# Sixteen of 1290 row gathers issued row by row from SyncE

## The diff under test

In each relational layer eight tiles (92, 165, 238, ... 603) are no longer gathered by GpSimd. SyncE copies their rows, one DMA of 1 KB for each, into two buffers `GS` that lie in the array `ei`. The rows of a tile are spread over the steps from 12 tiles ahead of the row tile before it to 12 tiles ahead of its own; every eight rows SyncE loads eight byte addresses into registers, from `di`, where the indices of these tiles are put (and multiplied by 1024 by VectorE) ahead of the first layer. GpSimd's gathers keep 16 buffers, counted over the tiles that are left to it. TensorE waits for the rows of such a tile at a semaphore of their own.

```diff
@@ -32,6 +32,8 @@
 CH = 500
 NC = 5
 NG = 16
+ROW_TILES = [92 + 73 * j for j in range(8)]
+ROW_LEAD = 12
 NSL = 8
 NSS = 8
 AHEAD = 6
@@ -86,10 +88,24 @@
     return min(NCH, sum(1 + (u % 3 == 0) if u < 40 else 1 - u % 2 for u in range(t + 1 - LAG)))
 
 
+def row_plan():
+
+    plan = {}
+    for j, tile in enumerate(ROW_TILES):
+        lo, hi = (ROW_TILES[j - 1] - ROW_LEAD if j else 2), tile - ROW_LEAD
+        for r in range(128):
+            plan.setdefault(lo + r * (hi - lo) // 128, []).append((j, r))
+    return plan
+
+
 STEPS = apply_plan()
 COUNTS = adjacency_plan()
 GROUPS = [(2 * i, 2 * i + 1) for i in range(9)] + [(18,), (19, 20, 21)]
 LASTG = len(GROUPS) - 1
+ROWS = row_plan()
+
+POOLED = [n for n in range(2 * T) if n % T not in ROW_TILES]
+PLACE = {n: p for p, n in enumerate(POOLED)}
 NU = 2 * NC * LASTG
 HALVES = 6
 D_LOAD = {418 + 6 * q: q for q in range(JB)}
@@ -143,7 +159,7 @@
     e.sem_clear(sem)
 
 
-def program(nc, x, ramp, ramp_col, srcT, dstT, etT, wT, large, small, basis, coeff, bias, W_in, b_in, W_agg, W_self,
+def program(nc, x, ramp, ramp_col, src_rows, srcT, dstT, etT, wT, large, small, basis, coeff, bias, W_in, b_in, W_agg, W_self,
             b_rows, W_out, b_out, out):
     def dram(name, shape, dt=F32):
         return nc.dram_tensor(name, shape, dt, kind="Internal").ap()
@@ -216,6 +232,9 @@
         degb = sb("degb", [128, N], F32)
         rdc = sb("rdc", [128, JB], F32)
         hT = sb("hT", [128, 2, N], F32)
+
+        GS = ei[:, 0:512].bitcast(F32).rearrange("p (s f) -> p s f", f=256)
+        GS8 = ei[:, 0:512].bitcast(U8).rearrange("p (s f) -> p s f", f=4 * D)
         mask = sb("mask", [128, NW], F32)
         df, sf, aq, offf, rowf = lay(hT[:, :, :].rearrange("p k n -> p (k n)"), *[((T,), F32)] * 3, ((NA,), F32), ((NB,), F32))
 
@@ -258,6 +277,7 @@
             sem("s_" + n) for n in ("iota", "prep", "idn", "zero", "chk", "red", "flag"))
 
         s_land = [sem(f"s_land{i}") for i in range(NG)]
+        s_ix, s_at, s_row = sem("s_ix"), sem("s_at"), [sem("s_row0"), sem("s_row1")]
         s_sel, s_sum = sem("s_sel"), sem("s_sum")
 
         s_za = sem("s_za")
@@ -315,10 +335,10 @@
             e.dma_start(bas1, basis[1].rearrange("b (k p) o -> p b k o", p=128)).then_inc(s_bas1, 16)
 
         def rows_of(e, n, table):
-            t = n % T
+            t, slot = n % T, PLACE[n] % NG
             k = edge_rows(t)
-            e.indirect_dma_start(G[0:k, n % NG, :], None, table, bass.IndirectOffsetOnAxis(ap=si[0:k, t:t + 1], axis=0)).then_inc(
-                s_land[n % NG], 16)
+            e.indirect_dma_start(G[0:k, slot, :], None, table, bass.IndirectOffsetOnAxis(ap=si[0:k, t:t + 1], axis=0)).then_inc(
+                s_land[slot], 16)
 
         def pool_setup(e):
             e.wait_ge(s_src, 16)
@@ -397,11 +417,14 @@
             e.wait_ge(s_prep, 40)
             e.tensor_scalar(mask[:, 0:NW - 1], pd1[:, 1:NW], 0.0, None, ALU.is_lt).then_inc(s_mask, 1)
             e.memset(mask[:, NW - 1:NW], 1.0).then_inc(s_mask, 1)
+            e.wait_ge(s_ix, 32)
+            at = di[0:33, 0:len(ROW_TILES) * 64]
+            e.tensor_scalar(at, at, 4 * D, None, ALU.mult).then_inc(s_at, 1)
 
         def pool_fast(e):
-            for n in range(FIRST, 2 * T):
-                if n >= NG:
-                    e.wait_ge(s_sum, n - NG + 1)
+            for p in range(FIRST, len(POOLED)):
+                n = POOLED[p]
+                e.wait_ge(s_sum, POOLED[p - NG] + 1)
                 if n == T:
                     e.wait_ge(s_h1, 16 * NW)
                 rows_of(e, n, x if n < T else H1)
@@ -910,6 +933,10 @@
             e.wait_ge(s_dcv, b + 1)
             e.matmul(bank[6 + c % 2][:, 0:CH], Mr[0:PB, 0, :], Dr[0:PB, b % 5, :], start=(j == 0), stop=(j == JB - 1)).then_inc(s_dpe, 1)
 
+        def row_number(l, t):
+
+            return l * len(ROW_TILES) + ROW_TILES.index(t)
+
         def pe_sums_of(e, l, t):
 
             wg = l * NA + t // TA
@@ -921,9 +948,16 @@
             for c in range(2):
                 for i in range(TA):
                     n, k = l * T + t - TA + 1 + i, edge_rows(t - TA + 1 + i)
-                    if c == 0:
-                        e.wait_ge(s_land[n % NG], 16 * (n // NG + 1))
-                    mm = e.matmul(bank[2 + wg % 3][:, c * 128:(c + 1) * 128], G[0:k, n % NG, c * 128:(c + 1) * 128],
+                    if n in PLACE:
+                        rows = G[0:k, PLACE[n] % NG, c * 128:(c + 1) * 128]
+                        if c == 0:
+                            e.wait_ge(s_land[PLACE[n] % NG], 16 * (PLACE[n] // NG + 1))
+                    else:
+                        q = row_number(l, n - l * T)
+                        rows = GS[:, q % 2, c * 128:(c + 1) * 128]
+                        if c == 0:
+                            e.wait_ge(s_row[q % 2], 16 * 128 * (q // 2 + 1))
+                    mm = e.matmul(bank[2 + wg % 3][:, c * 128:(c + 1) * 128], rows,
                                   S[0:k, n % NSS, :], start=(i == 0), stop=(i == TA - 1))
                     if c == 1:
                         mm.then_inc(s_sum, 1)
@@ -982,9 +1016,40 @@
                 e.wait_ge(s_w1p, 8 * WPE)
             e.dma_start(xw[:, g % 2, :], x[bass.ds(r, 128), :]).then_inc(s_xw[g % 2], 16)
 
+        def sp_indices(e):
+
+            e.dma_start(di[0:1, 0:len(ROW_TILES) * 64], src_rows[0:1, :]).then_inc(s_ix, 16)
+            e.dma_start(di[32:33, 0:len(ROW_TILES) * 64], src_rows[1:2, :]).then_inc(s_ix, 16)
+
+        def bytes_of(table):
+            return table.bitcast(U8).rearrange("(o n) f -> o (n f)", o=1)
+
+        def sp_rows(e, l, t):
+
+            table = bytes_of(x if l == 0 else H1)
+            for j, r in ROWS.get(t, []):
+                q = l * len(ROW_TILES) + j
+                if l == 0 and j + r == 0:
+                    e.wait_ge(s_at, 1)
+                if l == 1 and j + r == 0:
+                    e.wait_ge(s_h1, 16 * NW)
+                if r == 0 and q > 1:
+                    e.wait_ge(s_sum, (q - 2) // len(ROW_TILES) * T + ROW_TILES[(q - 2) % len(ROW_TILES)] + 1)
+                if r % 8 == 0:
+                    half, at = divmod(j * 128 + r, len(ROW_TILES) * 64)
+                    _, regs[:] = nc.values_load_multi_w_load_instructions(
+                        di[32 * half:32 * half + 1, at:at + 8], engines=[mybir.EngineType.SP], min_val=0, max_val=(N - 1) * 4 * D,
+                        skip_runtime_bounds_check_because="indices are numbers of rows of the table")
+                e.dma_start(GS8[r:r + 1, q % 2, :], table[0:1, bass.ds(regs[r % 8], 4 * D)]).then_inc(s_row[q % 2], 16)
+
+        regs = []
+
         def sp_layer(e, l):
+            if l == 0:
+                sp_indices(e)
             for t in range(T + (TAIL if l == 0 else 2)):
                 n = l * T + t
+                sp_rows(e, l, t)
                 for g, k in STEPS[l].get(t, []):
                     if l == 0 and k == 9:
                         e.wait_ge(s_h1w, g + 1)
@@ -1716,6 +1781,8 @@
         "x": np.asarray(x),
         "ramp": np.arange(NB, dtype=np.float32).reshape(1, NB),
         "ramp_col": np.arange(128, dtype=np.float32).reshape(128, 1),
+        "src_rows": np.ascontiguousarray(np.concatenate([np.asarray(src).reshape(-1)[128 * t:128 * (t + 1)] for t in ROW_TILES])
+                                         .reshape(2, len(ROW_TILES) * 64)),
         "srcT": tiles(src, 0),
         "dstT": tiles(dst, N - 1),
         "etT": tiles(edge_type_8, 0),
@@ -1738,7 +1805,7 @@
     nc = bacc.Bacc("TRN2", target_bir_lowering=False, num_devices=1)
     h = {k: nc.dram_tensor("in_" + k, v.shape, mb.dt.from_np(v.dtype), kind="ExternalInput").ap() for k, v in arrays.items()}
     o = nc.dram_tensor("out", (N, D), mb.dt.float32, kind="ExternalOutput").ap()
-    program(nc, h["x"], h["ramp"], h["ramp_col"], h["srcT"], h["dstT"], h["etT"], h["wT"], h["large"], h["small"], h["basis"], h["coeff"], h["bias"],
+    program(nc, h["x"], h["ramp"], h["ramp_col"], h["src_rows"], h["srcT"], h["dstT"], h["etT"], h["wT"], h["large"], h["small"], h["basis"], h["coeff"], h["bias"],
             h["W_in"], h["b_cols"], h["W_agg"], h["W_self"], h["b_rows"], h["W_out"], h["b_out"], o)
     r = run(nc, [{"in_" + k: v for k, v in arrays.items()}], core_ids=[0])
     return r.results[0]["out"]
```

## What the kernel has to compute

```python
for l in range(2):                                   # relational layers
    W = einsum('rb,bio->rio', coeff[l], basis[l])    # 8 relations
    all_h = einsum('ni,rio->rno', h, W)
    msg = all_h[etype, src] * norm                   # one row for each edge
    h = segment_sum(msg, dst, num_segments=2500) + bias[l]
    if l == 0: h = relu(h)
x = layernorm(x + h)
h = x @ W_in + b_in                                  # then three mean layers
for l in range(3):
    agg = segment_sum(h[src], dst) / deg
    h = relu(agg @ W_agg[l] + h @ W_self[l] + b_hid[l])
out = layernorm(x + h @ W_out + b_out)
```

## Where the time went without the edit

| | before |
|---|---|
| median of 3 runs | 2271.61 us (2270.07 to 2276.96) |
| the profiled execution's own time | 2268.88 us |
| its span in the trace | 2267.1 us |
| TensorE busy | 1759.5 us, 78% |
| VectorE busy | 1152.8 us, 51% |
| ScalarE busy | 476.5 us, 21% |
| GpSimd busy | 1238.0 us, 55% |
| mean granted clock of TensorE | 0.889 |
| DMA queue of GpSimd's gathers (q0) | 62016 packets, 169.04 MB, 26.4% of 16 engines |
| DMA queue with SyncE's transfers (q1) | 77166 packets, 45.62 MB, 7.1% of 16 engines |

### One profiled run, no edit

How to read it: one execution, slowest core, us unless ns; L and a number is a source line. 1 busy time by engine, 2 the same in 40 slices (tenths; PEclk the granted TensorE clock), 3 DMA queues, 4 the chain that set the end, 5 groups by cost and what they waited for, 6 DMA issues and landing times.

```text
span 2267.1 us, 32084 instructions
## 1 busy us (share of the span) xinstructions
PE 1759.5 (78%) x9593; PEld 1469.9 (65%) x9593; DVE 1152.8 (51%) x4021; ACT 476.5 (21%) x1011; POOL 1238.0 (55%) x1302
## 2 busy tenths in 40 slices
PE   5677777667767777746787788778887898899997
PEld 3566565556556656635666677667666777677776
DVE  6757744444544445425565555656444455332345
ACT  2001111111111111101122221222244411343332
POOL 6666666666666666456666666666666656200000
PEclk9888889888888888877899899888988998999999
DMA  6333333333333333223333333433444433130011
GB/s 229 95 93 100 102 98 99 99 100 100 97 101 101 97 102 100 79 85 109 108 103 112 110 106 105 111 107 105 131 132 134 127 90 112 38 94 16 1 37 46
DMA packets 144350, 221.63 MB, mean 98 GB/s; under 512 B 79231, under 2 KB 99599, under 8 KB 144175
## 3 DMA queue, kind: packets, MB, share of 16 engines
q0 software_dynamic: 62016, 169.04, 26.4%
q1 hardware_dynamic: 77166, 45.62, 7.1%
q10 hardware_dynamic: 4992, 4.88, 0.7%
HBM read 202.30 MB, written 17.13 MB: 97 GB/s over the span
## 4 chain that ended last, share of the span: by engine, by line
PE 60%; another core or an unknown queue 12%; DVE 12%; issue 11%; ACT 3%; DVEq 1%; DMA 1%; POOL 0%; ACTq 0%; SPq 0%; POOLq 0%
PE bank L926 23%; PE bank L794 13%; PE bank L1125 8%; DVE RY L588 4%; PE bank L777 3%; PE bank L844 3%; DVE RY L577 2%; PE bank L1091 2%; PE bank L1135 1%; DVE RY L464 1%; PE bank L823 1%; PE bank L776 1%; DVE RY L463 1%; DVE bank L434 1%
## 5 line engine op out<-in xcount | busy, mean ns | idle before, releaser
L926 PE MATMUL bank<-RY 128*128 128x128 f32 x5160 | 803.8, 310 | 120.1 <-issue 110.7
L926 PEld LDWEIGHTS bank<-RY 128*128 128x128 f32 x5160 | 765.1, 224 | 174.1 <-issue 145.6
L320 POOL DMA_INDIRECT RY<-H,si x645 | 615.4, 954 | 378.7 <-issue 156.5
L320 POOL DMA_INDIRECT RY<-in_x,si x645 | 617.9, 958 | 329.4 <-issue 159.9
L588 DVE TENSOR_SCALAR RY<-iot,c,wgt 128x128 f32<-128x128 f32 x1290 | 457.2, 359 | 605.2 <-remote 295.0
L647 ACT CAST RY<-bank 128x320 uint8<-128x320 f32 x215 | 91.4, 425 | 930.0 <-remote 537.1
L777 PE MATMUL bank<-RY 128*128 128x320 bf16 x645 | 200.6, 336 | 96.8 <-issue 50.9
L794 PE MATMUL bank<-RX,RY 128*128 128x256 f32 x704 | 200.0, 408 | 56.1 <-issue 38.3
L577 DVE TENSOR_TENSOR RY<-RY,bank 128x256 f32 x430 | 178.2, 414 | 64.7 <-PE bank L926 26.3
L1125 PE MATMUL bank<-Ar,hs 125*128 125x500 f32 x800 | 204.2, 405 | 0.0
L464 DVE TENSOR_SCALAR RY<-iotN,bcol 128x320 bf16<-128x320 f16 x645 | 198.9, 308 | 0.0
(11 more groups left out here) (130 smaller groups left out, 1169.3 us busy)
## 6 DMA issues: line engine op xcount, KB each, us to landing
RY<-in_x,si POOLq DMA_INDIRECT x645
RY<-H,si POOLq DMA_INDIRECT x645
Ad<-RY SPq DMA_DIRECT2D x215, 40.0 KB
A<-Ad SPq DMA_DIRECT2D x22, 312.5 KB
D<-Ad SPq DMA_DIRECT2D x20, 305.2 KB
RX<-in_basis ACTq DMA_DIRECT2D x2, 2048.0 KB
AhG<-Ad SPq DMA_DIRECT2D x6, 610.4 KB
H<-RY SPq DMA_DIRECT2D x22, 128.0 KB
```

Source lines behind the costliest of these rows:

```text
L320: e.indirect_dma_start(G[0:k, n % NG, :], None, table, bass.IndirectOffsetOnAxis(ap=si[0:k, t:t + 1], axis=0)).then_inc(s_land[n % NG], 16)
L926: mm = e.matmul(bank[2 + wg % 3][:, c * 128:(c + 1) * 128], G[0:k, n % NG, c * 128:(c + 1) * 128], S[0:k, n % NSS, :], start=(i == 0), sto ...
```

## Forecast, written ahead of the run

The prediction took the round trip of GpSimd's gathers, with sixteen buffers in flight, to set the pace of both relational layers, not TensorE's work. 2271.6 - 23.7 (gathers) + 10 (start) + 3 (small transfers) = 2261 us, between 2245 and 2288.

## On the chip

New time over old: 1.0595, so slower.

| | before | after |
|---|---|---|
| median | 2271.3 us | 2406.0 us |
| ratio to before | | 1.0595, 95% interval 1.0578 to 1.0611 |
| span of the profiled execution | 2267.1 us | 2392.5 us |
| gathers of GpSimd, first layer, first to last | 4.8 to 946.7 us | 4.9 to 1023.2 us |
| gathers of GpSimd, second layer | 974.0 to 1940.8 us | 1049.9 to 2066.2 us |

A forecast was written before the change was run, and what follows sets the result against it.

The forecast's parts named there:

- SyncE keeps up with the rows: On SyncE's queue: 128 rows issued while 73 tiles pass, 107 us, 0.83 us each; larger transfers go out 0.51 us apart.
- The strongest way to a slower time: On SyncE: one-row transfers, index loads included, cost over 0.83 us each; at 1.0 us up to 2400 us, milder form 2290.
- 0.28 for slower: Whole kernel: chance given to a slower time, beside 0.50 for faster by over 0.3% and 0.22 for within 0.3%.
- Sixteen gathers less are worth 23.7 us: GpSimd's gathers, both layers: eight tiles fewer in each, 8 x 1.46 + 8 x 1.50 = 23.7 us, if rows land in time.
- The start costs 10 of 13 us: VectorE's first selection matrix waits for indices behind SyncE's weight loads, from 19.70 to about 33 us; 10 us taken as lost.
- The small transfers cost 3 us: On the shared DMA engines: the 2048 small transfers add 3 us, an estimate.

## Afterwards

### Why the prediction was wrong

The change was forecast to take the kernel from 2271.6 to 2261 us; it took it to 2406 us (ratio 1.0595). The main cause is SyncE's time. It needed 0.925 us for each row with all its other work. The rows of one tile, 128, had to be issued in the 107 us that 73 tiles took before, which leaves 0.83 us for each. So it fell behind, TensorE stood idle for 109 us ahead of ten of the sixteen tiles whose rows SyncE copied (up to 16.5 us for one), and the pipeline took SyncE's pace: 947 us for the 1024 rows of the first layer and 946 for those of the second. With the same transfers issued by ScalarE, which has time, the kernel took 2294 us and no tile waited; with all transfers left on SyncE but at fixed addresses, without register moves and loads (4119 instructions in place of 6368), it took 2285 us and no tile waited either. With eight neighbouring rows in each transfer, the same bytes and packets in 256 transfers, it took 2266 us.

- **SyncE keeps up with the rows: this step failed.** The prediction compared 0.51 us, the distance of large weight loads at the start, with the 0.83 us, and took SyncE otherwise for waiting. A single-row transfer is in fact cheaper than that, 0.322 us with its register move. But the comparison left out what stands beside it on the same queue in one period, the 73 tiles from one tile with copied rows to the next. Undisturbed that is 128 x 0.322 = 41 us for the rows, 16 x 0.81 = 13 us for the address loads, and for some 16 stores of the adjacency matrix, 1.44 us each in an undisturbed stretch, 23 us, with the stores of nodes about 80 of 107 us. That would still fit. What overfills it is that SyncE is held up for 0.70 us again and again while it works: 1134 times in 6368 instructions from 36 to 2000 us, so that the period takes 128 x 0.925 = 118 us. The sign of it was already in the trace before, where a register move ahead of a store took 29 ns in the median and 700 ns at most.

  ```profile
  L975 SPq MOVE Ad<-RY x215: 3/29/700, 159.3 to 1606.4; - x108
  ```

- **The strongest way to a slower time** was named as just this, over 0.83 us for each row, with 2400 us for 1.0 us. It came true, at 0.925 us. That its price met the measured time is luck: sixteen tiles late by 128 - 107 = 21 us each would be 336 us and a time of about 2600 us, while at the measured 0.925 us they would be late by 11 us each, 176 us in all. It had been given only a part of the 0.28 for slower, since the calculation had shown room that was not there; the range of 2245 to 2288 us left it out.
- **Sixteen gathers less are worth 23.7 us: held in its size.** Without rows and without indices the kernel took 2246.6 us, ratio 0.9904, that is 22 us. The reason given for it, sixteen gathers in flight whose round trip sets the pace, does not hold: counted in the kernel before by the packets of their queue, 48 to a gather, a gather's last packet starts 2.4 us after its issue in the median, and about two are under way at a time. The pitch of 1.46 us is about the 1.25 us from one gather to the next where GpSimd waits for nothing, and beside it the waits for buffers. The size was right without that reason.
- **The start costs 10 of 13 us: somewhat too small.** VectorE's first selection matrix came at 35.7 us in place of 19.7, 16 us later, and the indices' loads and wait cost 14 us: without rows the ratio was 0.9965 with them and 0.9904 without.
- **The small transfers cost 3 us: too small.** Where nothing waits for rows, the transfers cost 23 us (fixed addresses, 1.0065, against no rows, 0.9965). About 2050 bare waits on SyncE that move nothing cost 10 us (1.0008), and 256 transfers of eight rows, with as many packets as the 2048 of one row, cost 7 us with their register loads (0.9997). So the packets alone do not make the 23 us; the number of SyncE's instructions seems to have a part in it. How either slows the gathers was not shown.

In us of 2271, 22 were gained by the gathers, 14 lost at the start, 23 lost by transfers and SyncE's instructions where it is not saturated, and 120 by its saturation (1.0595 against 1.0065): -22 + 14 + 23 + 120 = 135. Each part is the difference of two kernels in a row, so the sum is no check of its own. Against the kernel with the rows on ScalarE, the saturation comes to 107 us.

What makes the 0.70 us is open, but the traces bound it. The hold-ups are no wait for a place in a DMA queue alone: 2048 met waits in place of the transfers brought 530 of them more than the kernel without rows had, all the transfers with fixed addresses only 299 more. And they come only beside the gathers: 1133 of the 1134 begin within 2.4 us of the issue of a gather, which is the time until its last packet starts. In the 180 us in which the last gather was older than that, SyncE executed 750 instructions with one hold-up, where its mean rate would give some 134. In the run with bare waits and in the one with fixed addresses none began outside those 2.4 us (268 and 175 instructions there). A stretch of this kind in the kernel after lies between these two gathers:

```profile
502.39 0.94 POOL L340 DMA_INDIRECT RY<-in_x,si  x1 [0.30 <-issue]
514.31 0.94 POOL L340 DMA_INDIRECT RY<-in_x,si  x1 [10.97 <-PE bank L960]
```

The hold-ups do not start again at once with the gathers. After this pause the first one comes 6.9 us after the gather at 514.31, behind 37 instructions of SyncE; at the start the gathers resume at 39.0 us, and the first hold-up comes at 43.9. So gathers under way, or something that runs only with them, are needed for the hold-ups, but do not bring them at every instruction, and why they do was not shown; too slow a supply of instructions while gathers run is one possibility that no run here tests. The Trainium skill, "Runtime: NRT & Kernel Launch", section Instruction fetch mechanics, says that an engine's sequencer fetches its next instructions by itself while it executes, and that this is hidden behind the issue. By that rule the supply is not the cause; no run here shows whether it is.

### What to carry to other kernels

Before work is moved to an engine that looks idle, add up all that its queue does in one period, moves, register loads, checks and stores included. Take each at its mean while the rest of the kernel runs, not at its median alone; a maximum 20 times the median on a trivial instruction is a warning. An engine that paces 128 small issues against a fixed number of tiles has a threshold: with a third of SyncE's time free (long gaps of 637 and 717 us in 1964) the kernel lost under 1%, with almost none free SyncE set the time of the whole kernel, which lost 6%. And an operand that the first useful instruction waits for is better placed ahead of the bulk loads on its queue than behind them; here it stood behind and cost 14 us, though no run tried the other order.

### What the runs showed of the hardware

- Where nothing holds it up, a one-row transfer of 1 KB costs SyncE 0.23 us, 0.322 us from row to row with its register move; a load of eight registers from SBUF costs 0.78 us.
- Each one-row transfer makes two packets: SyncE's queue has 81266 of them after and 77170 without rows, 4096 more for 2048 transfers. The Trainium skill, "DMA: Bandwidth & Descriptors", section Why a DMA increments its semaphore by 16 and not by 1, says that only the DMA engines that such a transfer uses, 16 at most, each post one increment after their data, and that the issuing sequencer writes the rest of the 16 itself. The packets agree, with one engine for one row (one packet of 1024 bytes and one of 4 for each transfer) and eight for eight rows (4096 packets more for 256 transfers).
- SyncE's instructions of any kind are at times held up for 0.70 us: 1134 times in 6368 after, 209 times in 2082 before. On ScalarE, with the same rows, it was 162 times in 5781.
- In the kernel after, 1133 of these 1134 hold-ups begin within 2.4 us of the issue of one of GpSimd's gathers. A pause in the gathers is a pause in the hold-ups.
